# A decayed neighbour sum in a graph layer: both row groups of a step in one transpose bank, one mask and one carry; the second stream 6 ticks behind the first; x turned two tiles at a time

## The chip, the cores and the metric

The kernel runs on one core of a Trainium2 chip. The metric is device time in microseconds (us) of one execution. The kernel before takes 249.0 us (median of three runs, 245.91 to 249.66).

## What is computed

The input x is 4096 x 64, adj is a 4096 x 4096 matrix of zeros and ones (about one in a thousand is one), the weight 64 x 64 and the bias 64.

```python
h = jnp.maximum(_layernorm(x, axis=-1), 0.0)
support = h @ weight
mask = (adj != 0)
rank = jnp.cumsum(mask, axis=1)          # how many neighbours up to this column
deg  = rank[:, -1:]
k    = jnp.minimum(deg, 100.)
pos  = rank - (deg - k)
w    = mask * jnp.where(pos > 0, 0.5 ** (k - pos), 0.0)
x    = x + w @ support + bias
```

A neighbour's weight is one half to the power of the number of neighbours that follow it in its row. So the kernel walks through the columns from the last to the first and needs, at each block of columns, the count that the blocks to the right of it have left: this count is the carry.

## The kernel before

**Tiling.** The rows are four super-blocks of 1024 rows. Two streams work on two super-blocks each, one after the other: stream 0 (here A) and stream 1 (here B). The 1024 rows of a super-block are eight tiles of 128, in two groups g of four tiles (512 rows). The columns are cut into 32 blocks of 127 columns (`BC`) and a tail of 32: 33 steps for one super-block, 66 steps (`STEPS`) for a stream.

**One step of one group** (a unit; there are 264) is a round through three engines:
- `transpose`: four TensorE transposes of 128 x 128 (bf16 halves of the fp32 words of adj) into a PSUM bank `tr_ps`, 512 columns (L542);
- `mask`: VectorE compares the bank with zero and writes `mask_t` (L411). Row 0 of that tile is free for the carry;
- `count`: one TensorE matmul of the mask with a triangular matrix, 512 columns, into `cnt_ps` (L557), which has two banks for all units;
- `encode`: ScalarE takes the exponential of the counts and writes `wts`, the weights (L340);
- `carry`: VectorE reads the exponent field in row 0 of `wts` and writes it as a count into row 0 of the next step's mask (L422). The next `count` of this group waits for it;
- `product`: TensorE multiplies the weights with the block's 128 x 128 stationary matrix `sp` (fp32, high and low part of the support) and accumulates into `acc_ps` (L570). It comes `LAGS` steps later: 5 for A and 2 for B.

**Order.** A tick is one step of every stream at work. B starts `DELAY` = 14 ticks after A, so 14 ticks at the start hold A alone, 52 ticks hold both, and 14 ticks at the end hold B alone. A list `UNITS` gives the order of the units in a tick: A group 0, B group 0, A group 1, B group 1. For each unit TensorE issues the count of this unit, then the transposes for the same stream and group one step ahead (`following`), then one product. Units use the two transpose banks and the two count banks in turn. On VectorE a mask and a carry alternate.

**Columns.** adj is loaded by the SP queue in chunks of four blocks (2 MB) into `BUFS` = 5 buffers. The load into a buffer waits until its last block has been transposed.

**Norm work.** The layer norm, the transposition of h and the product with the weight are done in four sets e of 1024 rows and are threaded into the first 16 ticks by tables of tick numbers (`norm_work` on each engine): GpSimd subtracts the mean and scales (L263, L271, L275), TensorE turns the eight tiles of x with one fp32 transpose each (L511), ScalarE rectifies them into `h_t` (L354), TensorE makes 8 products of h with the weight (L519), ScalarE and VectorE split them into the high and low part (L361, L438). The products of the main walk need their set's part.

**Row end.** After 33 steps of a super-block ScalarE copies the accumulators (L382), TensorE turns them back (`turn`, L588, in two passes of four), VectorE adds x (L461), and the queue stores the rows. The stream's next super-block must not accumulate before that.

## Time and profile before

| | |
|---|---|
| median of three runs | 249.0 us (245.91 to 249.66) |
| profiled execution | 248.06 us |
| its span, first to last instruction | 246.2 us |
| TensorE matmul busy | 227.3 us (92%) |
| VectorE busy | 207.6 us (84%) |
| ScalarE busy | 195.6 us (79%) |
| GpSimd busy | 32.8 us (13%) |
| read from and written to memory | 68.32 MB and 1.05 MB, 282 GB/s over the span |
| granted TensorE clock, mean | 0.962 of full |

Busy shares are means over stages of different kinds: the start with the norm work, the long middle with both streams, and the end with B alone. The times of matmuls are modelled, and neighbouring ones overlap, so what a matmul costs its engine is read from the distance between the starts of neighbours rather than from its duration. The same holds for VectorE and ScalarE, where an operation can start a little before the one ahead of it has ended.

### The profile page before, as it was taken

The page shows a single profiled execution, that of the slowest core. Times are in us where ns is not written, and L with a number is a line of the kernel's source. Part 1 is how long each engine was busy: PE and PEld are TensorE (multiplying, and loading weights), DVE is VectorE, ACT ScalarE, POOL GpSimd, SP SyncE. Part 2 cuts the span into 40 slices and gives each one's busy share as a digit, 9 for nine tenths or more (in the row PEclk, how much of TensorE's full clock was granted, in tenths as well). Part 3 has the DMA queues.
Part 4 walks back from the last instruction along what each step waited for, and adds up shares of the span by engine and source line. Part 5 has one row for each costly group of instructions (what it writes and reads, how often), then busy time and mean ns, then how long its engine had stood idle before and what let it go on. Part 6 is the DMA issues. An engine that isn't in the chain of part 4 may idle for free.

```text
span 246.2 us, 5095 instructions
## 1 busy us (share of the span) xinstructions
PE 227.3 (92%) x1724; PEld 149.8 (61%) x1755; DVE 207.6 (84%) x547; ACT 195.6 (79%) x291; POOL 32.8 (13%) x80
## 2 busy tenths in 40 slices
PE   7465789889999999999999999999999999999995
PEld 2353576666666666666666666676666666567554
DVE  4658546656999999999989999989999999878881
ACT  3466646656999999999997999988999999867783
POOL 5554571960000000000000000000000000000000
PEclk9998867897999999999999999999999999999998
DMA  7999999903798999969999999996999999000101
GB/s 214 362 358 390 385 390 387 381 28 138 249 391 312 398 326 389 320 231 374 312 389 339 349 328 340 336 366 228 392 365 390 335 369 344 25 0 3 43 3 43
DMA packets 38376, 69.69 MB, mean 283 GB/s; under 512 B 2000, under 2 KB 33744, under 8 KB 38352
## 3 DMA queue, kind: packets, MB, share of 16 engines
q1 hardware_dynamic: 37984, 68.96, 77.5%
q10 hardware_dynamic: 368, 0.41, 0.5%
q8 instruction: 15, 0.25, 0.4%
q14 instruction: 9, 0.07, 0.1%
HBM read 68.32 MB, written 1.05 MB: 282 GB/s over the span
## 4 chain that ended last, share of the span: by engine, by line
PE 80%; ACT 7%; DVE 3%; DMA 3%; POOL 2%; issue 2%; SPq 1%; DVEq 0%; POOLq 0%
PE acc_ps L570 28%; PE tr_ps L542 24%; PE cnt_ps L557 21%; PE acc_ps L519 3%; ACT wts L340 3%; DMA adj_sb<-in_adj 3%; PE acc_ps L588 3%; ACT h_t L354 2%; DVE mask_t L422 1%; PE acc_ps L511 1%; POOL xc L275 1%; POOL xc L263 1%; POOL stat L271 1%; ACT scratch L382 1%; SPq L207 1%
## 5 line engine op out<-in xcount | busy, mean ns | idle before, releaser
L340 ACT ACTIVATE wts<-cnt_ps,offset 128x512 fp32r<-128x512 f32 x264 | 179.9, 687 | 41.2 <-PE cnt_ps L557 21.9
L570 PE MATMUL acc_ps<-wts,sp 128*128 128x512 f32 x264 | 125.2, 486 | 0.0
L411 DVE TENSOR_SCALAR mask_t<-tr_ps 128x512 bf16<-128x512 bf16 x256 | 107.5, 421 | 20.8 <-PE tr_ps L542 20.5
L422 DVE TENSOR_SCALAR mask_t<-wts 1x512 bf16<-1x512 int32 x248 | 102.3, 413 | 8.2 <-ACT wts L340 4.9
L542 PE MATMUL tr_ps<-ident_h,adj_sb 128*128 128x128 bf16 x1056 | 104.2, 223 | 4.9 <-DMA adj_sb<-in_adj 1.7
L542 PEld LDWEIGHTS tr_ps<-ident_h,adj_sb 128*128 128x128 bf16 x1056 | 83.2, 101 | 34.1 <-issue 3.4
L557 PE MATMUL cnt_ps<-mask_t,cnt_rest 128*128 128x512 bf16 x218 | 86.2, 396 | 6.2 <-DVE mask_t L422 4.5
L557 PEld LDWEIGHTS cnt_ps<-mask_t,cnt_rest 128*128 128x128 bf16 x248 | 24.4, 99 | 47.0 <-DVE mask_t L422 37.5
L570 PEld LDWEIGHTS acc_ps<-wts,sp 128*128 128x128 f32 x264 | 50.4, 195 | 0.4 <-ACT wts L340 0.3
L519 PE MATMUL acc_ps<-w_sb,h_t 64*128 64x64 f32 x64 | 8.7, 290 | 2.5 <-ACT h_t L354 2.5
L519 PEld LDWEIGHTS acc_ps<-w_sb,h_t 64*128 64x128 f32 x64 | 8.1, 201 | 3.5 <-ACT h_t L354 3.5
L354 ACT ACTIVATE h_t<-acc_ps 64x512 f32<-64x512 f32 x8 | 8.8, 1099 | 0.0
L588 PEld LDWEIGHTS acc_ps<-pair,scratch 128*128 128x128 f32 x64 | 8.2, 191 | 0.7 <-issue 0.5
L588 PE MATMUL acc_ps<-pair,scratch 128*128 128x64 f32 x64 | 8.0, 270 | 0.2 <-ACT scratch L382 0.2
L324 POOL TENSOR_TENSOR x_sb<-x_sb,bias_sb 128x128 f32<-128x128 f32 x16 | 7.4, 498 | 0.0
L271 POOL TENSOR_TENSOR stat<-stat,power 128x8 f32<-128x8 f32 x4 | 6.8, 1703 | 0.3
L275 POOL TENSOR_TENSOR xc<-xc,stat 128x128 f32<-128x128 f32 (+1 forms) x14 | 6.6, 498 | 0.3
L461 DVE TENSOR_TENSOR x_sb<-acc_ps,x_sb 128x256 f32<-128x256 f32 x8 | 3.3, 417 | 3.5 <-PE acc_ps L588 3.5
L347 ACT ACTIVATE scratch<-xc 128x512 f32<-128x512 f32 x4 | 2.5, 626 | 4.1 <-DVE xc L475 2.5
L502 PE MATMUL acc_ps<-mask_tail 128*128 128x512 bf16 x9 | 4.0, 631 | 1.5 <-DVE mask_tail L464 1.5
L511 PE MATMUL acc_ps<-ident,xc 128*64 128x128 f32 x32 | 5.2, 318 | 0.0
L263 POOL TENSOR_TENSOR xc<-x_sb,stat 128x128 f32<-128x128 f32 x12 | 5.0, 449 | 0.3
(52 smaller groups left out, 47.0 us busy)
## 6 DMA issues: line engine op xcount, KB each, us to landing
adj_sb<-in_adj SPq DMA_DIRECT2D x26, 2036.0 KB, 9.5
adj_sb<-in_adj SPq DMA_DIRECT2D x4, 2160.0 KB, 9.5
adj_sb<-in_adj SPq DMA_DIRECT2D x2, 1016.0 KB, 8.4
adj_sb<-in_adj SPq DMA_DIRECT2D x1, 1020.0 KB, 8.6
out_x<-x_sb SPq DMA_DIRECT2D x7, 128.0 KB, 1.7
x_sb<-in_x SPq DMA_DIRECT2D x3, 256.0 KB, 7.1
adj_sb<-in_adj SPq DMA_DIRECT2D x1, 512.0 KB, 4.5
adj_sb<-in_adj SPq DMA_DIRECT2D x1, 508.0 KB, 5.7
```

What stands on the lines that cost most here:

```text
L271: pool.tensor_tensor(stat[:, 3, e], stat[:, 2, e], power[:], ALU.pow).then_inc(root_ready, 1)
L275: pool.tensor_tensor(at, at, per_row(stat[:, 3, e, t:t + tiles], D), ALU.mult).then_inc(scaled[e], 1)
L340: act.activation(wts[st][g][:, j % SLOTS[st]], cnt_ps[:, i % 2], ACT.Exp, bias=offset[:, kind:kind + 1], scale=LN2).then_inc(wts_ready, 1)
L354: act.activation(h_t[:, q * ROWS:(q + 1) * ROWS].rearrange("d (p t) -> d t p", t=TILES)[:, h * GT:(h + 1) * GT], acc_ps[0:D, 2 + h].rearra ...
L411: dve.tensor_scalar(dst, tr_ps[i % 2][0:rows, 0:GR], 0.0, None, ALU.not_equal).then_inc(mask_ready, 1)
L422: dve.tensor_scalar(dst, wts[st][g][0:1, j % SLOTS[st]].bitcast(I32), CAP, 2.0 ** -23, ALU.min, ALU.mult).then_inc(carry_ready, 1)
L511: end = pe.transpose(acc_ps[0:D, 2 + h, t * P:(t + 1) * P], xc[:, e % 2, h * GT + t], ident[:])
L519: end = pe.matmul(acc_ps[:, 2, b * D:(b + 1) * D], h_t[:, at:at + P], w_sb[:], start=True, stop=True)
L542: end = pe.transpose(tr_ps[i % 2][:, t * P:(t + 1) * P], words[:, :, 1], ident_h[:])
L557: pe.matmul(cnt_ps[:, i % 2], weights[:], counts, start=True, stop=True).then_inc(counted, 1)
L570: end = pe.matmul(acc_ps[:, 2 * st + g], sp[:, BLOCKS - n], wts[st][g][:, j % SLOTS[st]], start=n == 0, stop=True, skip_group_check=True)
L588: end = pe.matmul(acc_ps[:, 2 * st + g, t * D:(t + 1) * D], scratch[:, g, t * P:(t + 1) * P], pair[:], start=True, stop=True)
```

## The change

- `ENTRIES` takes the place of `UNITS`: an entry is one step of one stream with both groups. One bank `tr_ps[st]` of 1024 columns holds the transposes of both groups, one for each stream. One mask operation covers all 1024 rows, and so does one carry operation, except in ticks with one stream alone, where the carry stays one operation for each group. Counts, encodes and products stay one for each group.
- `DELAY` is 6, so 6 ticks at each end hold one stream and 60 hold both (72 in all, where there were 80). `BUFS` is 4. `LAGS` is (5, 6), and in the ticks after A has no more steps both lags are worked off (`MADE`).
- In a tick with both streams TensorE issues for each group count, product, transposes; it was count, transposes, product. The transposes run two steps ahead instead of one, and their first instruction waits for the mask that last read the same bank, which stands on VectorE behind the carry of the entry ahead.
- In a tick with one stream TensorE issues both counts, then all products, then the transposes of both groups.
- x is turned with two tiles in one 128 x 128 transpose (four for a set, where there were eight). `h_t` keeps two sets with 32 columns of overlap, which VectorE copies (`overlap`), is cleared once (128 x 2112), and both halves are rectified one behind the other in one slot. The stages of the norm work stand in the first 18 entries. GpSimd centres set 2 before it scales set 1, and set 3 before it scales set 2. The weight is loaded twice (64 rows each).
- The last accumulator copy of group 1 goes from ScalarE to VectorE. A row of blocks is stored by one transfer instead of two, save the last.

```diff
-    BUFS = 5
-    DELAY = 14
-    LAGS = (5, 2)
+    BUFS = 4
+    DELAY = 6
+    NEAR = 4
+    LAGS = (5, 6)
...
         def following(i):
-            k, st, j, g = UNITS[i]
-            if j + 1 < STEPS:
-                yield AT[st, j + 1, g]
-            if st == 0 and k == DELAY - 1:
-                yield AT[1, 0, g]
+            k, st, j = ENTRIES[i]
+            if st == 0 and k <= NEAR:
+                yield AT[0, j + 1]
+            if (st or k >= NEAR) and j + 2 < STEPS:
+                yield AT[st, j + 2]
+            if st == 0 and k in (DELAY - 2, DELAY - 1):
+                yield AT[1, k - DELAY + 2]
...
+        for i, (k, st, j) in enumerate(ENTRIES):
+            for of in ((0, 1) if k >= STEPS else (st,)):
+                lag = max(1, LAGS[of] - max(0, k - STEPS + 1))
+                to = min(k - of * DELAY - lag, STEPS - 1)
+                while made[of] <= to and not (made[of] == to and to % ALL == 0 and to > 0):
+                    MADE[i].append((of, made[of]))
+                    made[of] += 1
...
             def mask(i):
-                dve.tensor_scalar(dst, tr_ps[i % 2][0:rows, 0:GR], 0.0, None, ALU.not_equal).then_inc(mask_ready, 1)
+                dve.tensor_scalar(dst, tr_ps[st][0:rows], 0.0, None, ALU.not_equal).then_inc(mask_ready, 1)
...
             def carry(i):
+                if alone(k):
+                    for g in range(2):
+                        dve.wait_ge(wts_ready, 2 * i + g + 1)
+                        dve.tensor_scalar(dst[:, group(g)], fields[:, group(g)], CAP, 2.0 ** -23, ALU.min, ALU.mult
+                                          ).then_inc(carry_ready, 1)
+                else:
+                    dve.wait_ge(wts_ready, 2 * i + 2)
+                    dve.tensor_scalar(dst, fields, CAP, 2.0 ** -23, ALU.min, ALU.mult).then_inc(carry_ready, 1)
...
-            def transpose(i):
-                if i >= 2:
-                    pe.wait_ge(mask_ready, i - 1)
+            def transpose(i, g):
+                if g == 0:
+                    if j:
+                        pe.wait_ge(mask_ready, AT[st, j - 1] + 1)
...
-                count(i)
-                for nxt in following(i):
-                    transpose(nxt)
-                products(st, j, g)
-                if k >= STEPS:
-                    products(0, k, g)
+                if alone(k):
+                    count(i, 0)
+                    count(i, 1)
+                    for g in range(2):
+                        products(i, g)
+                    for nxt in following(i):
+                        transpose(nxt, 0)
+                        transpose(nxt, 1)
+                else:
+                    for g in range(2):
+                        count(i, g)
+                        products(i, g)
+                        for nxt in following(i):
+                            transpose(nxt, g)
...
             def transpose_x(e):
-                        end = pe.transpose(acc_ps[0:D, 2 + h, t * P:(t + 1) * P], xc[:, e % 2, h * GT + t], ident[:])
+                    end = pe.transpose(acc_ps[:, 2, t // 2 * P:(t // 2 + 1) * P],
+                                       xc[:, e % 3, t:t + 2].rearrange("p t d -> p (t d)"), ident[:])
```

How the change moves instructions is seen best in the order that each engine gets. First TensorE in the middle of the program, where both streams are at work. This is before: `tr_ps0` and `tr_ps1` are the two transpose banks, `wts01` is stream 0, group 1, `mask_t1` is the mask of stream 1.

```order
L542 MATMUL tr_ps0<-ident_h,adj_sb 128x128 x4
L570 MATMUL acc_ps<-wts01,sp 128x512
L557 MATMUL cnt_ps<-mask_t1,cnt_rest 128x512
L542 MATMUL tr_ps1<-ident_h,adj_sb 128x128 x4
L570 MATMUL acc_ps<-wts11,sp 128x512
L557 MATMUL cnt_ps<-mask_t0,cnt_rest 128x512
L542 MATMUL tr_ps0<-ident_h,adj_sb 128x128 x4
```

And this is the same engine at such a place of the changed program, where `tr_ps1` and `wts1` belong to stream 1 with both groups.

```order
L628 MATMUL acc_ps<-wts1,sp 128x512
L599 MATMUL tr_ps1<-ident_h,adj_sb 128x128 x4
L615 MATMUL cnt_ps<-mask_t1,cnt_rest 128x512
L628 MATMUL acc_ps<-wts1,sp 128x512
L599 MATMUL tr_ps1<-ident_h,adj_sb 128x128 x4
L615 MATMUL cnt_ps<-mask_t0,cnt_rest 128x512
L628 MATMUL acc_ps<-wts0,sp 128x512
```

The product, which stood behind four transposes, now stands behind the count, and two units of one stream follow each other. On VectorE, at the same stage, the order before was this.

```order
L422 TENSOR_SCALAR mask_t1<-wts10 1x512
L411 TENSOR_SCALAR mask_t1<-tr_ps1 128x512
L422 TENSOR_SCALAR mask_t0<-wts01 1x512
L411 TENSOR_SCALAR mask_t0<-tr_ps0 128x512
L422 TENSOR_SCALAR mask_t1<-wts11 1x512
L411 TENSOR_SCALAR mask_t1<-tr_ps1 128x512
```

VectorE in the changed program, both streams at work:

```order
L462 TENSOR_SCALAR mask_t0<-wts0 1x1024
L444 TENSOR_SCALAR mask_t0<-tr_ps0 128x1024
L462 TENSOR_SCALAR mask_t1<-wts1 1x1024
L444 TENSOR_SCALAR mask_t1<-tr_ps1 128x1024
L462 TENSOR_SCALAR mask_t0<-wts0 1x1024
L444 TENSOR_SCALAR mask_t0<-tr_ps0 128x1024
```

There are half as many operations, each twice as wide, and the mask of a stream directly follows the carry of the same stream. The third place is TensorE at the end of the changed program, in the ticks that hold only stream 1; each count row is a new tick.

```order
L615 MATMUL cnt_ps<-mask_t,cnt_rest 128x512 x2
L628 MATMUL acc_ps<-wts,sp 128x512 x8
L599 MATMUL tr_ps<-ident_h,adj_sb 128x128 x8
L615 MATMUL cnt_ps<-mask_t,cnt_rest 128x512 x2
L628 MATMUL acc_ps<-wts,sp 128x512 x6
L599 MATMUL tr_ps<-ident_h,adj_sb 128x128 x8
L615 MATMUL cnt_ps<-mask_t,cnt_rest 128x512 x2
L628 MATMUL acc_ps<-wts,sp 128x512 x4
L638 MATMUL acc_ps<-pair,scratch 128x64 x8
L615 MATMUL cnt_ps<-mask_tail,cnt_tail 128x512 x2
```

Before, a tick in this stage held two or at most four products; now the first ones hold eight, and both passes of the turn stand in one place.

## Rows read from the trace of the kernel before

**Rows 1.** The page: busy time, share and instructions of each engine.
```profile
PE 227.3 (92%) x1724; PEld 149.8 (61%) x1755; DVE 207.6 (84%) x547; ACT 195.6 (79%) x291; POOL 32.8 (13%) x80
```
**Rows 2.** Windows, L340 alone: start:end, length, ACT busy (encodes), PEclk, DMA share, GB/s.
```profile
25.10:53.30 28.20, 10.74 (x16) 0.80 0.91 337
...
59.10:214.10 155.00, 139.42 (x205) 1.00 0.91 331
214.10:240.20 26.10, 18.71 (x28) 1.00 0.03 11
```
**Rows 3.** Windows: length, busy of PE, PEld, DVE, ACT, POOL; PEclk, DMA share, GB/s.
```profile
0.00:10.00 10.00, 6.16 (x28) 2.56 (x28) 5.46 (x14) 4.08 (x6) 6.64 (x25) 1.00 0.87 270
10.00:20.00 10.00, 6.50 (x58) 5.03 (x60) 5.58 (x14) 6.19 (x10) 3.75 (x11) 1.00 1.08 365
20.00:30.00 10.00, 7.15 (x48) 4.77 (x47) 7.22 (x17) 5.45 (x9) 6.07 (x12) 0.83 1.05 388
30.00:40.00 10.00, 8.71 (x46) 6.48 (x47) 5.96 (x14) 5.48 (x9) 5.29 (x11) 0.66 1.05 389
```
**Rows 4.** Timeline, both streams: start, us, what, [idle before it].
```profile
100.97 0.10 PEld L557 LDWEIGHTS cnt_ps<-mask_t,cnt_rest 128*128 128x128 bf16 x1 [0.15 <-DVE mask_t L422]
...
101.20 0.39 PE L542 MATMUL tr_ps<-ident_h,adj_sb 128*128 128x128 bf16 x4
101.22 0.40 DVE L422 TENSOR_SCALAR mask_t<-wts 1x512 bf16<-1x512 int32 x1
101.37 0.19 PEld L570 LDWEIGHTS acc_ps<-wts,sp 128*128 128x128 f32 x1
101.39 0.48 PE L570 MATMUL acc_ps<-wts,sp 128*128 128x512 f32 x1
101.62 0.43 DVE L411 TENSOR_SCALAR mask_t<-tr_ps 128x512 bf16<-128x512 bf16 x1
101.71 0.10 PEld L557 LDWEIGHTS cnt_ps<-mask_t,cnt_rest 128*128 128x128 bf16 x1 [0.15 <-DVE mask_t L422]
```
**Rows 5.** Timeline, just behind a stall of TensorE, with VectorE ahead of it.
```profile
65.02 0.40 DVE L422 TENSOR_SCALAR mask_t<-wts 1x512 bf16<-1x512 int32 x1
...
65.24 0.10 PEld L557 LDWEIGHTS cnt_ps<-mask_t,cnt_rest 128*128 128x128 bf16 x1 [0.15 <-issue]
...
65.35 0.41 DVE L411 TENSOR_SCALAR mask_t<-tr_ps 128x512 bf16<-128x512 bf16 x1
...
65.99 0.10 PEld L557 LDWEIGHTS cnt_ps<-mask_t,cnt_rest 128*128 128x128 bf16 x1 [0.15 <-issue]
```
**Rows 6.** Timeline, stream B alone, a unit with two products.
```profile
222.06 0.39 PE L557 MATMUL cnt_ps<-mask_t,cnt_rest 128*128 128x512 bf16 x1
...
222.49 0.70 PE L570 MATMUL acc_ps<-wts,sp 128*128 128x512 f32 x2
222.49 0.69 ACT L340 ACTIVATE wts<-cnt_ps,offset 128x512 fp32r<-128x512 f32 x1 [0.29 <-PE cnt_ps L557]
...
223.03 0.39 PE L557 MATMUL cnt_ps<-mask_t,cnt_rest 128*128 128x512 bf16 x1
...
223.29 0.41 DVE L422 TENSOR_SCALAR mask_t<-wts 1x512 bf16<-1x512 int32 x1
```
**Rows 7.** Groups of like instructions by form: busy us, mean ns of one, idle before.
```profile
L411 DVE TENSOR_SCALAR mask_t<-tr_ps 128x512 bf16<-128x512 bf16 x256 | 107.5, 421 | 20.8 <-PE tr_ps L542 20.5
...
L422 DVE TENSOR_SCALAR mask_t<-wts 1x512 bf16<-1x512 int32 x248 | 102.3, 413 | 8.2 <-ACT wts L340 4.9
...
L354 ACT ACTIVATE h_t<-acc_ps 64x512 f32<-64x512 f32 x8 | 8.8, 1099 | 0.0
L519 PE MATMUL acc_ps<-w_sb,h_t 64*128 64x64 f32 x64 | 8.7, 290 | 2.5 <-ACT h_t L354 2.5
...
L588 PE MATMUL acc_ps<-pair,scratch 128*128 128x64 f32 x64 | 8.0, 270 | 0.2 <-ACT scratch L382 0.2
...
L461 DVE TENSOR_TENSOR x_sb<-acc_ps,x_sb 128x256 f32<-128x256 f32 x8 | 3.3, 417 | 3.5 <-PE acc_ps L588 3.5
...
L442 DVE TENSOR_TENSOR sp<-acc_ps,sp 128x64 fp32r<-128x64 f32 x1 | 0.2, 214 | 0.0
```

More of the change, by code:

```diff
@@ L230, in _ @@
                 columns(i, c * CB, (c + 1) * CB).then_inc(adj_landed[i % BUFS], 16)
-            for row in [(0, 0, 1), (0, 1, 1)]:
-                store(*row)
+            for row in LAST:
+                if row not in stored and row != (1, 1):
+                    store(*row)
             q = super_of(1, 1)
@@ L303, in _ @@
             centre(1)
+            centre(2)
+            scale(1, 2)
             const(pool.memset(cnt_tail[:], -1.0))
@@ L332, in _, with encode @@
             act.activation(stat[:, 3, 3], stat[:, 3, 3], ACT.Exp).then_inc(warm_ready, 1)
-            act.dma_start(w_raw[:], weight[:, :]).then_inc(w_landed, 16)
-            def encode(i):
-                _, st, j, g = UNITS[i]
+            for h in range(2):
+                act.dma_start(w_raw[h * D:(h + 1) * D], weight[:, :]).then_inc(w_landed, 16)
+            def encode(i, g):
+                _, st, j = ENTRIES[i]
                 n = j % ALL
                 kind = 0 if n == 0 else 2 if n == BLOCKS else 1
-                act.wait_ge(counted, i + 1)
-                act.activation(wts[st][g][:, j % SLOTS[st]], cnt_ps[:, i % 2], ACT.Exp,
+                act.wait_ge(counted, 2 * i + g + 1)
+                act.activation(wts[st][:, j % SLOTS[st], group(g)], cnt_ps[:, g], ACT.Exp,
                                bias=offset[:, kind:kind + 1], scale=LN2).then_inc(wts_ready, 1)
@@ L549, in count @@
                     pe.wait_ge(mask_ready, i + 1)
-                    weights, counts = cnt_first, mask_t[st][:, 0, g]
+                    weights, counts = cnt_first, mask_t[st][:, 0]
                 else:
-                    pe.wait_ge(carry_ready, CARRIES[AT[st, j - 1, g] + 1])
-                    weights, counts = (cnt_tail, mask_tail[:, g]) if n == BLOCKS else (cnt_rest, mask_t[st][:, n % 2, g])
-                if i >= 2:
-                    pe.wait_ge(wts_ready, i - 1)
-                pe.matmul(cnt_ps[:, i % 2], weights[:], counts, start=True, stop=True).then_inc(counted, 1)
@@ L575, in products @@
-            def products(st, j, g):
-                late = j - LAGS[st] - 1
-                if 0 < late < STEPS and late % ALL == 0:
-                    product(st, late, g)
-                if 0 <= late + 1 < STEPS and (late + 1 == 0 or (late + 1) % ALL):
-                    product(st, late + 1, g)
+                    pe.wait_ge(carry_ready, CARRIES[st, j - 1, g])
+                    weights, counts = (cnt_tail, mask_tail) if n == BLOCKS else (cnt_rest, mask_t[st][:, n % 2])
+                if i:
+                    pe.wait_ge(wts_ready, 2 * i + g - 1)
@@ new lines, in count, with products @@
+                pe.matmul(cnt_ps[:, g], weights[:], counts[:, group(g)], start=True, stop=True).then_inc(counted, 1)
+            def products(i, g):
+                for st, j in MADE[i]:
+                    s, n = j // ALL, j % ALL
+                    if s == 0:
+                        if st == 0 and n % LB == 0:
+                            pe.wait_ge(parts_ready, n // LB + 1)
+                        elif n == 0:
+                            pe.wait_ge(parts_ready, SETS + 1)
+                    elif n == 0:
+                        pe.wait_ge(rows_summed[st][g], s)
+                    pe.wait_ge(wts_ready, 2 * AT[st, j] + g + 1)
+                    end = pe.matmul(acc_ps[:, 2 * st + g], sp[:, BLOCKS - n], wts[st][:, j % SLOTS[st], group(g)],
+                                    start=n == 0, stop=True, skip_group_check=True)
+                    if n == BLOCKS:
+                        end.then_inc(product_done[st][g], 1)
```

333 lines of the change are left out of this document (167 added, 166 removed).

## The prediction, made before the changed kernel ran

> **What bounds the kernel now.** I read the page first: TensorE's matmuls are busy for 92% of the span, VectorE for 84%, ScalarE for 79% [rows 1]. Three engines so close to full need a reading by stage. The windows with the encodes counted give it [rows 2]. From 59.1 to 214.1 us both streams run: 205 encodes, four in a tick, so 51 ticks in 155.0 us, 3.04 each. At the end one stream runs alone: 28 encodes, 14 ticks in 26.1 us, 1.86 each, although TensorE has only half the work of a tick there. At the start 8 ticks of stream A alone (16 encodes) take 28.2 us, 3.5 each, with the granted clock at a mean of 0.80, that is, partly at 1.2 instead of 2.4 GHz.
>
> The timeline says who holds a unit in the long stage [rows 4]. Count's weight load starts at 100.97 and the next one at 101.71: 0.74 us a unit, 2.98 a tick. The label there names VectorE's carry: it ends at 101.62, and the load comes 0.09 later. This looks like VectorE's doing. But a place just behind a stall shows otherwise [rows 5]: VectorE runs ahead there, its operations start only 0.33 apart (65.02, 65.35), the count waits for nothing that the profile knows ("issue"), and still the units are 0.75 apart (65.24, 65.99). So TensorE holds the pace and VectorE sits just under it.
>
> What fills 0.74 us? Three times 512 columns. From count to transposes is about 0.23, from there to the product 0.19, from the product to the next count 0.32 (101.39 to 101.71) [rows 4]. Where two products stand together, both and the step to the next count take 0.54 (222.49 to 223.03) [rows 6]; against 0.32 for one, the second costs 0.22. The first is 0.10 dearer. Its fp32 weights take 0.19 to load, and the load starts only 0.02 before the product, with short transposes ahead of it; the second one's load lies beside 512 columns that stream. I take this for the cause of the 0.10.
>
> **TensorE in the new order.** With the product behind the count, its load has the count's 0.22 to hide in. A unit is then 0.22 + 0.22 + 0.23 = 0.67 to 0.68, a tick 2.7. If the load isn't hidden, it stays at 0.74 and 2.98.
>
> **VectorE's wider operations.** No row shows 1024 columns. An operation of 256 fp32 columns takes 417 ns and one of 64 takes 214 [rows 7]: 1.06 ns a column and a fixed 146. Mask and carry take 421 and 413 for 512, so 275 above that fixed part, about half that rate. With 1024 columns they should take 0.146 + 0.55 = 0.70 us; starts that were 0.33 apart [rows 5] should be 0.61 apart. The bounds are 0.42 (width is free) and 0.84 (width costs like two operations, no gain). A tick needs four: 2.4 us, against 2.7 before. VectorE is no bound.
>
> By the formulas in "VectorE: DVE Perf Modes" of the Trainium skill (section on the fixed extra latency of SBUF-source operations), an estimate at its half rate is 0.66 for the mask and 0.59 for the carry; they give 0.39 for today's mask, where the trace has 0.42. They would make the tick about 0.15 shorter than the loop below.
>
> **A new wait.** The transposes of stream A now wait for the mask that last read A's bank, and that mask stands on VectorE behind A's carry, which waits for the encode of group 1. This closes a loop once a tick: count of group 1 to its encode 0.43 (222.06 to 222.49), encode to carry 0.80 (222.49 to 223.29) [rows 6], carry to mask 0.61, mask to its end 0.70 (both above), to the transposes 0.08 (like the carry's 0.09 [rows 4]), four transposes before the next count of group 1 0.2. Sum 2.82 us. What queues behind the waiting transposes is everything on TensorE: the second group's count, then stream B. The plain chain of a stream (counts 0.22 + 0.22 + 0.23 before group 1's, then 0.43 + 0.80 + 0.70 + 0.09) is 2.7. ScalarE needs four encodes at under 0.69. So a tick with both streams is 2.82, held by a loop of latencies, with TensorE at 2.7 right below. With the bounds for VectorE it is 2.7 (TensorE takes over) to 3.05. It was 2.98.
>
> **The start.** Ticks 0 to 5 follow much the same chain as now; a rectification of both halves in one slot and GpSimd's later start with set 1 cost a little, the earlier third load gives a little back. I take the first encode of tick 6 at 26.5 instead of 25.1 [rows 2]. In tick 6 the transposes run two steps ahead, so A's third chunk must be there, behind A's first two, B's first and x: 9.1 MB. The queues moved 2.7, 3.65 and 3.9 MB in the first three stretches of 10 us [rows 3], so it lands near 29 to 30. Tick 7 starts at 31.5. Ticks 7 to 11 are 5 x 2.82 = 14.1 us plus three sets of norm work. Each has two rectifications of 1.1 in one piece on ScalarE and 16 matmuls, 2.2 us in sum, on TensorE [rows 7], one behind the other; I take 3.2 a set after slack, 9.6. Turning x and stretches at the low clock add 1.8; now the clock is at 0.83 and 0.66 there [rows 3]. Bounds: nothing, and all five ticks with TensorE at half clock, 5.4 a tick, +13. Tick 12 then starts at 57.0.
>
> **The middle.** Ticks 12 to 65: 54 x 2.82 = 152.3. Two row ends fall in it. They cost 155.0 - 51 x 2.98 = 3.0 now, 1.5 each [rows 2]. A row's turn is 16 matmul instructions, 64 for four rows with 8.0 us busy [rows 7], 2.0 a row; they now come in one piece, with VectorE's two additions waiting behind it, so 2.3 each, 4.6. Tick 66 starts at 213.9.
>
> **The end.** Six ticks of B alone. Both lags are worked off there, so TensorE has 8, 8, 6, 4, 4 products at 0.22, two counts (0.44) and eight transposes (0.45): 2.65, 2.65, 2.2, 1.8 and, without transposes but with a turn of 2.0, 3.5. Sum 12.8, against 1.73 a tick for the bare chain (0.43 + 0.80 + 0.41 + 0.09). Now the first encode of the last tick comes some 0.9 before 240.2 [rows 2] and the span ends 6.9 later; one product less for each group and a copy on another engine save 0.4: 6.5. End 19.3, where 33.0 are spent now.
>
> **Sum.** 57.0 + 152.3 + 4.6 + 19.3 = 233.2 for the span, against 246.2. The profiled run took 248.06, 1.9 more than its span: 235.1. That run is 0.9 us under the median of 249.0, well inside the spread shown. I say 235. The gain is 13.7 at the end, about 0.16 for each tick with both streams, and what the start gives: 8 fewer ticks of A alone, much of it lost to the denser norm work.
>
> **Rivals.**
> - *TensorE takes over*, the mask's loop being shorter than read (VectorE's wide operations cheaper): 2.7 a tick, 59 ticks x 0.12 = 7 less: 228. For it: the loop's two longest new terms are extrapolated.
> - *The reorder gives nothing.* The 0.10 isn't the exposed load, TensorE stays at 2.98: 59 x 0.16 = 9.4 more, 244.5. The rows against it: the first of two products is dear and the second isn't [rows 6]. "TensorE: Matmul & The Clock Gate" in the Trainium skill (step-by-step section) says that the engine pulls weight loads ahead of running matmuls; by that rule alone the load would be hidden in both orders, and this rival would hold. In the trace the load begins 0.02 before its product, and the rule doesn't describe it.
> - *The transfers bound it.* A tick needs 2 x 1024 rows x 127 columns x 4 bytes = 1.04 MB; at 2.82 us that is 369 GB/s. The queue has shown 389 for 10 us [rows 3], which would allow 2.67. Between the release of a buffer and its need lie four to five ticks, over 11 us, so four buffers suffice if the rate holds. At 361 GB/s a tick is 2.88 and the time 239.
> - *Slower than before*, by the same mechanism: the queue drains between chunks since only four buffers are open. It decides below 340 GB/s (3.06 a tick, 249). At 331, the long stage's mean now [rows 2], it is 3.14 and 254. That mean is one of demand, not of ability, which speaks against it.
> - *The start costs more.* TensorE at 1.2 GHz through ticks 7 to 11: +13, 248. For it: the stage is full of waits, as now, and the clock is low now [rows 3].
>
> **Chances.** Forecast (2.75 to 2.9 a tick, own range 229 to 240) 0.55; TensorE takes over 0.17; transfers bind mildly 0.10; reorder gives nothing 0.08; dear start 0.06; slower by starved buffers 0.04. About 2%, 5 us, is what a measurement can tell from no change. Faster by over 2% (under 244.0) takes the first three and a part of the fourth: 0.84. Within 2%: 0.12. Slower: 0.04. The range 226 to 245 reaches over the bounds of the tick from 2.7 to 2.98 and leaves out the last cases.
>
> **What would show it.** Right: encodes four to 2.8 us in the middle; the product starts 0.22 behind the count and the unit is under 0.70 when nothing waits; TensorE's transposes wait for the mask, not for a transfer; VectorE's operations last 0.70 and it is busy for about 85% of the middle; loads land in under 10 us; six ticks at the end in about 14. Wrong: a product-to-transpose distance over 0.3; masks of 0.84; waits of transposes for adj beyond tick 10; tick 12 later than 62.

## The result and the profile after the change

The changed kernel takes 239.97 us (median of four runs, 238.76 to 241.23), the kernel before 249.33 beside it (four runs, 245.91 to 253.08). The ratio is 0.969, with a 95% interval of 0.9638 to 0.9743: faster by 3.1%. An execution over 1.5% above the fastest of its kernel counts as slow and stays out of this ratio, which puts the kernel before at 247.7 here, and without such executions its medians beside the three groups of experiments below are 247.9, 246.6 and 247.9. The forecast was 235, with a range of 226 to 245: 14 us below the 249.0 of before, where the two medians lie 9.4 apart and the ratio gives 7.7. The profiled execution took 238.76 us, its span 236.3.

First the page of the changed kernel: the busy times, against [rows 1].

```profile
PE 215.8 (91%) x1707; PEld 139.1 (59%) x1739; DVE 184.5 (78%) x303; ACT 192.2 (81%) x290; POOL 33.9 (14%) x80
```

VectorE has 244 operations fewer and is busy 23 us less. Next the windows with the encodes alone (L370 here): start and end, length, busy time and number of encodes, granted clock, share of the transfers, GB/s. They answer to [rows 2]: ticks 0 to 5 with A alone, ticks 12 and 13, ticks 14 to 65 with both streams, and the six ticks of B alone.

```profile
8.00:28.90 20.90, 7.82 (x12) 0.67 1.07 371
...
56.70:63.50 6.80, 5.47 (x9) 1.00 0.89 309
63.50:216.20 152.70, 142.67 (x209) 1.00 0.88 322
216.20:236.30 20.10, 7.76 (x12) 0.96 0.08 27
```

And one stretch without a row end or a starved transfer, cut from the first encode of tick 18 to that of tick 36: 72 encodes, and one that runs over the edge of the window.

```profile
74.84:125.48 50.64, 49.47 (x73) 1.00 1.00 365
```

50.64 / 18 = 2.81 us for a tick with both streams, where the forecast had 2.82 and the kernel before 2.98 in its steady timeline (3.04 with all that lies between). The same cut for the kernels of the experiments is used below. The groups that the change touched, with the mean of one operation in ns, against [rows 7]:

```profile
L462 DVE TENSOR_SCALAR mask_t<-wts 1x1024 bf16<-1x1024 int32 x114 | 78.8, 691 | 28.8 <-ACT wts L370 21.1
L444 DVE TENSOR_SCALAR mask_t<-tr_ps 128x1024 bf16<-128x1024 bf16 x128 | 86.2, 674 | 10.6 <-PE tr_ps L599 10.5
...
L388 ACT ACTIVATE h_t<-acc_ps 64x512 f32<-64x512 f32 x8 | 4.9, 618 | 0.1
```

The timeline of the steady stage, against [rows 4]: start, length, engine, line and instruction, and in brackets the idle time before it and what ended it.

```profile
69.31 0.68 DVE L462 TENSOR_SCALAR mask_t<-wts 1x1024 bf16<-1x1024 int32 x1
69.46 0.10 PEld L615 LDWEIGHTS cnt_ps<-mask_t,cnt_rest 128*128 128x128 bf16 x1
...
69.92 0.67 DVE L444 TENSOR_SCALAR mask_t<-tr_ps 128x1024 bf16<-128x1024 bf16 x1
...
70.15 0.10 PEld L615 LDWEIGHTS cnt_ps<-mask_t,cnt_rest 128*128 128x128 bf16 x1
...
70.72 0.68 DVE L462 TENSOR_SCALAR mask_t<-wts 1x1024 bf16<-1x1024 int32 x1
...
70.91 0.10 PEld L615 LDWEIGHTS cnt_ps<-mask_t,cnt_rest 128*128 128x128 bf16 x1
...
71.33 0.67 DVE L444 TENSOR_SCALAR mask_t<-tr_ps 128x1024 bf16<-128x1024 bf16 x1
...
71.59 0.10 PEld L615 LDWEIGHTS cnt_ps<-mask_t,cnt_rest 128*128 128x128 bf16 x1
...
72.09 0.23 PEld L599 LDWEIGHTS tr_ps<-ident_h,adj_sb 128*128 128x128 bf16 x4 [0.25 <-DVE mask_t L444]
...
72.28 0.10 PEld L615 LDWEIGHTS cnt_ps<-mask_t,cnt_rest 128*128 128x128 bf16 x1
```

Carry and mask start 69.92 - 69.31 = 0.61 apart. The units, from count to count, are 0.69 (69.46 to 70.15), 0.76, 0.68 and 0.69: the four-unit tick has a pace of about 0.69 and one unit is a little longer, where transposes wait for a mask. The loop of the forecast can be followed in these rows. The count of group 1 at 69.46 leads over its encode to the carry at 70.72, 1.26 later. The mask starts 0.61 after that and lasts 0.67, the transposes follow 0.09 behind its end, and the next count of group 1 comes 0.19 after them, at 72.28: 2.82 for the round. The waits summed over the run say the same:

```profile
PEld tr_ps L599 <- issue: 42.0, 154, 1.1
...
PEld tr_ps L599 <- DVE mask_t L444: 21.9, 77, 0.5
...
PEld tr_ps L599 <- DMA adj_sb<-in_adj: 3.8, 4, 1.7
```

These are idle times of the weight loader, most of them covered by a running matmul; only the part beyond that lengthens a tick. The last row holds four cases. Two matter: one of 1.69 at 30.5 us, in the start, and one of 1.42 in tick 51.

### The profile page after: what moved, and what is told of

Its sections match the earlier page's. It is cut to its first block, busy times and chain, and to the rows that moved or that the text cites. A ratio compares the mean times of both kernels' runs of the same rounds, so it can differ in the third digit from the quotient of the medians.

```text
span 236.3 us, 4697 instructions
## 1 busy us (share of the span) xinstructions
PE 215.8 (91%) x1707; PEld 139.1 (59%) x1739; DVE 184.5 (78%) x303; ACT 192.2 (81%) x290; POOL 33.9 (14%) x80
## 4 chain that ended last, share of the span: by engine, by line
PE 64%; DMA 13%; ACT 10%; SPq 5%; issue 3%; DVE 3%; another core or an unknown queue 1%; DVEq 0%; ACTq 0%
PE acc_ps L628 22%; PE tr_ps L599 21%; PE cnt_ps L615 18%; DMA adj_sb<-in_adj 13%; ACT wts L370 6%; SPq L236 3%; PE acc_ps L575 2%; SPq L225 2%; PE acc_ps L638 2%; ACT h_t L388 1%; DVE mask_t L462 1%; ACT scratch L416 1%; ACT sp L395 1%; DVE mask_t L444 1%
## 5 line engine op out<-in xcount | busy, mean ns | idle before, releaser
L370 ACT ACTIVATE wts<-cnt_ps,offset 128x512 fp32r<-128x512 f32 x264 | 179.4, 688 | 35.3 <-PE cnt_ps L615 25.6
L628 PE MATMUL acc_ps<-wts,sp 128*128 128x512 f32 x264 | 142.0, 557 | 2.0 <-DVE sp L481 1.0
L599 PEld LDWEIGHTS tr_ps<-ident_h,adj_sb 128*128 128x128 bf16 x1056 | 63.9, 101 | 69.5 <-issue 42.0
L462 DVE TENSOR_SCALAR mask_t<-wts 1x1024 bf16<-1x1024 int32 x114 | 78.8, 691 | 28.8 <-ACT wts L370 21.1
L444 DVE TENSOR_SCALAR mask_t<-tr_ps 128x1024 bf16<-128x1024 bf16 x128 | 86.2, 674 | 10.6 <-PE tr_ps L599 10.5
L615 PE MATMUL cnt_ps<-mask_t,cnt_rest 128*128 128x512 bf16 x219 | 83.6, 386 | 9.0 <-DVE mask_t L458 4.4
L458 DVE TENSOR_SCALAR mask_t<-wts 1x512 bf16<-1x512 int32 x20 | 8.0, 416 | 3.3 <-ACT wts L370 2.9
L575 PE MATMUL acc_ps<-w_sb,h_t 128*128 128x64 f32 x64 | 9.5, 312 | 0.0
L575 PEld LDWEIGHTS acc_ps<-w_sb,h_t 128*128 128x128 f32 x64 | 9.1, 227 | 0.0
L353 POOL TENSOR_TENSOR x_sb<-x_sb,bias_sb 128x128 f32<-128x128 f32 x16 | 8.5, 566 | 0.3 <-POOL pair L344 0.3
L388 ACT ACTIVATE h_t<-acc_ps 64x512 f32<-64x512 f32 x8 | 4.9, 618 | 0.1
## 6 DMA issues: line engine op xcount, KB each, us to landing
adj_sb<-in_adj SPq DMA_DIRECT2D x26, 2036.0 KB, 10.2
```

Source lines behind the costliest of these rows:

```text
L353: pool.tensor_tensor(at, at, bias_sb[:].unsqueeze(1).broadcast_to([P, 2, D]), ALU.add).then_inc(x_biased, 1)
L370: act.activation(wts[st][:, j % SLOTS[st], group(g)], cnt_ps[:, g], ACT.Exp, bias=offset[:, kind:kind + 1], scale=LN2).then_inc(wts_ready, 1)
L388: act.activation(h_t[half, e % 2, 0:ROWS].rearrange("d (p t h) -> d h p t", t=GT, h=2)[:, h], acc_ps[half, 2].rearrange("d (t p) -> d p t" ...
L444: dve.tensor_scalar(dst, tr_ps[st][0:rows], 0.0, None, ALU.not_equal).then_inc(mask_ready, 1)
L458: dve.tensor_scalar(dst[:, group(g)], fields[:, group(g)], CAP, 2.0 ** -23, ALU.min, ALU.mult).then_inc(carry_ready, 1)
L462: dve.tensor_scalar(dst, fields, CAP, 2.0 ** -23, ALU.min, ALU.mult).then_inc(carry_ready, 1)
```

## The experiments

Eleven kernels ran. Those of one group ran beside the same runs of the kernel before: 250.61 us (seven runs, 246.29 to 252.11) for the first four, 251.74 (six runs, 246.19 to 253.65) for the next four, and 247.89 (eleven runs, 245.08 to 251.29) for the last three. The ratios of the first four divide by 249.8, so the quotient with the 247.9 from above stands beside each. The changed kernel itself (239.97) ran in none of these groups, so differences from it of 1 or 2 us are read from the traces.

### The order alone, in the kernel before

```diff
                 count(i)
-                for nxt in following(i):
-                    transpose(nxt)
                 products(st, j, g)
                 if k >= STEPS:
                     products(0, k, g)
+                for nxt in following(i):
+                    transpose(nxt)
```

> The kernel before with one edit: TensorE issues the product ahead of the four transposes in every unit. Theory (the exposed fp32 weight load costs 0.10 us a unit, and TensorE holds the pace of the long stage): a unit falls from 0.745 to about 0.69, a tick with both streams from 2.98 to 2.75, the time from 249 to about 237. Rival 1 (weight loads are pulled ahead anyway): 249, a unit stays at 0.745. Rival 2 (VectorE really holds the pace, as the label of the wait says): a unit stays at 0.74 since its operations are as many and as long as before.

It took 240.52 us (239.58 to 241.63), ratio 0.9631 [0.9554, 0.9708] (0.970 with 247.9): as much as the whole change gives. About 237 were expected. The page, the windows of the stages with L340 alone, and the steady cut (tick 18 to 36) with the busy times of PE, PEld, DVE, ACT and POOL:

```profile
PE 218.3 (92%) x1755; PEld 139.7 (59%) x1755; DVE 199.4 (84%) x547; ACT 195.1 (82%) x291; POOL 32.8 (14%) x80
```

```profile
54.10:203.20 149.10, 141.43 (x208) 1.00 0.94 344
203.20:238.00 34.80, 19.42 (x29) 0.97 0.05 16
```

```profile
67.56:117.14 49.58, 49.58 (x433) 31.08 (x432) 49.17 (x144) 49.47 (x73) 0.00 (x0) 1.00 1.00 369
```

49.58 / 18 = 2.75 for a tick, 0.689 a unit. VectorE's operations are exactly those of before, 512 columns wide, 547 of them. So the steady 0.74 of before [rows 4] was not VectorE's, whatever its label said. Who holds the 0.689 can't be read from this row, since ScalarE is as full as TensorE in it; the kernel with the transposes together, below, tells them apart. The timeline of this kernel:

```profile
100.80 0.10 PEld L557 LDWEIGHTS cnt_ps<-mask_t,cnt_rest 128*128 128x128 bf16 x1
...
100.85 0.19 PEld L570 LDWEIGHTS acc_ps<-wts,sp 128*128 128x128 f32 x1
...
101.30 0.23 PEld L542 LDWEIGHTS tr_ps<-ident_h,adj_sb 128*128 128x128 bf16 x4 [0.26 <-issue]
...
101.49 0.10 PEld L557 LDWEIGHTS cnt_ps<-mask_t,cnt_rest 128*128 128x128 bf16 x1
```

The fp32 weights of the product load at 100.85, right behind those of the count, while the count's 512 columns stream. Before, they loaded behind four short transposes. Count and product together take 0.50 (100.80 to 101.30), the transposes 0.19. Per unit the move saves 0.744 - 0.689 = 0.055 us, half of the 0.10 that the prediction read. It had added up 0.67: 0.44 for count and product, which take 0.06 more, and 0.23 for the transposes, which take 0.04 less. That the load is what the order hides is read from these starts and from the second of two products [rows 6]; no run changed the load itself. For the stages, the kernel before cut in the same way, at its first encodes of tick 14 and of tick 66:

```profile
53.90:214.20 160.30, 141.90 (x208) 0.99 0.88 320
214.20:246.20 32.00, 19.33 (x28) 0.98 0.05 17
```

The start is the same (54.1 against 53.9), the 52 ticks of the middle are 11.2 shorter (160.3 to 149.1, 0.22 each as four units of 0.055), and the end is 2.8 longer (32.0 to 34.8), which is most of what is missing to the 237. In a tick of B alone the transposes now stand behind the products: the first such tick takes 2.86 instead of 2.43, and one where no product of A is left 1.83 instead of 1.69. That the next mask comes later there is the likely reason; no run shows it.

### The change with the order of before

```diff
                         count(i, g)
-                        products(i, g)
                         for nxt in following(i):
                             transpose(nxt, g)
+                        products(i, g)
```

> The changed kernel with the old order on TensorE in ticks with both streams: count, transposes, product for each group. Theory: the load is exposed again, 0.10 us for each of four units, against a loop that leaves 0.06 free: a tick of 2.98 instead of 2.81, about 10 us more, 250. Rival (loop of latencies alone sets the tick, TensorE has room): the transposes come earlier, so 240 or less.

It took 253.57 us (252.3 to 255.29), ratio 1.0156 [1.0073, 1.024] (1.023 with 247.9): everything else in the change, without the order, makes the kernel slower. Expected were ticks of 2.98 and 250, and the cut from tick 18 to 36 shows more:

```profile
77.49:133.35 55.86, 49.55 (x72) 1.00 0.91 330
```

55.86 / 18 = 3.10. The reason is in the weight loads:

```profile
83.24 0.10 PEld L615 LDWEIGHTS cnt_ps<-mask_t,cnt_rest 128*128 128x128 bf16 x1
83.53 0.23 PEld L599 LDWEIGHTS tr_ps<-ident_h,adj_sb 128*128 128x128 bf16 x4 [0.20 <-DVE mask_t L444]
83.72 0.19 PEld L628 LDWEIGHTS acc_ps<-wts,sp 128*128 128x128 f32 x1
84.06 0.10 PEld L615 LDWEIGHTS cnt_ps<-mask_t,cnt_rest 128*128 128x128 bf16 x1
```

The transposes of group 0 wait for the mask, and now a product with its exposed load stands between them and the count of group 1, which closes the loop. By the prediction's own terms that is 2.82 + 0.32 (one product to the next count [rows 4]) = 3.14. So the two parts of the change are not two sums to be added: the long loop that the wide mask brings is cheap only with the product ahead of the wait.

### Mask ahead of the carry

```diff
-                carry(i)
+                if alone(k):
+                    carry(i)
                 for nxt in after:
                     mask(nxt)
+                if not alone(k):
+                    carry(i)
```

> The changed kernel with VectorE's mask of the step after next ahead of the carry instead of behind it, in ticks with both streams. Theory (loops of latencies sit right at the tick): transposes no longer wait for the mask behind the carry, but the carry starts at about 2.2 us of its entry instead of 1.9 and its chain (0.75 more to the next count) needs 2.94: a tick of 2.9 to 2.95, 6 to 8 us more, about 247. Rival (TensorE alone sets 2.81 and VectorE's order is of no matter): 240.

244.54 us (244.0 to 245.04), ratio 0.979 [0.9722, 0.9858] (0.986 with 247.9), where about 247 were expected. The same cut:

```profile
76.69:129.40 52.71, 49.46 (x73) 1.00 0.97 352
```

52.71 / 18 = 2.93, the tick as expected. The transposes' waits for the mask are gone, but now the counts wait for the carry: 51 times and 12.5 us in sum, where it was 6 times and 3.6 in the changed kernel. The carry stands behind the mask now, and the mask behind its transposes. The order carry, then mask is the better one of the two.

### Two narrow operations for each wide one

```diff
-                dve.tensor_scalar(dst, tr_ps[st][0:rows], 0.0, None, ALU.not_equal).then_inc(mask_ready, 1)
+                for g in range(2):
+                    end = dve.tensor_scalar(dst[:, group(g)], tr_ps[st][0:rows, group(g)], 0.0, None, ALU.not_equal)
+                end.then_inc(mask_ready, 1)
...
-                    dve.tensor_scalar(dst, fields, CAP, 2.0 ** -23, ALU.min, ALU.mult).then_inc(carry_ready, 1)
+                    for g in range(2):
+                        end = dve.tensor_scalar(dst[:, group(g)], fields[:, group(g)], CAP, 2.0 ** -23, ALU.min, ALU.mult)
+                    end.then_inc(carry_ready, 1)
```

> The changed kernel with each 1024-column mask, and each 1024-column carry of the ticks with both streams, made by two operations of 512, the rest as it is. Theory: starts 0.335 apart, so carry to mask 0.67 instead of 0.61 and mask to its end 0.75 instead of 0.67; the loop through the mask grows by 0.14 to about 2.93, 7 us more, about 247; VectorE's starts alone need 2.68 a tick. Rival (the wider operations are of no worth, all comes from the order on TensorE and from the shorter delay): 240.

245.67 us (244.49 to 245.96), ratio 0.9826 [0.974, 0.9911] (0.991 with 247.9), where about 247 and ticks of 2.93 were expected:

```profile
77.46:130.36 52.90, 49.47 (x73) 1.00 0.96 349
```

52.90 / 18 = 2.94 a tick, 0.13 above the changed kernel, 5.7 us in the median. The width does matter here, although VectorE had time to spare: the operations stand in the loop through mask and transposes. In the kernel with the order alone VectorE works with the same narrow operations and the tick is 2.75.

### Transposes of both groups together

```diff
                         products(i, g)
-                        for nxt in following(i):
-                            transpose(nxt, g)
+                    for nxt in following(i):
+                        transpose(nxt, 0)
+                        transpose(nxt, 1)
```

> The changed kernel; in ticks with both streams TensorE issues count and product of group 0, count and product of group 1, and then the eight transposes, so group 1's count no longer stands behind transposes that wait for a mask. Theory (the tick of 2.81 is a loop through that mask, with TensorE's own pace right below it): the tick falls to TensorE's own 2.75, which the kernel before has with the product moved; 59 ticks x 0.06, about 3.5 us less, 236 to 237. Rival (2.81 is what TensorE needs with these banks): 240.

237.55 us (236.56 to 238.44), below every run of the changed kernel, where 236 to 237 were expected. The cut, with all engines as above:

```profile
75.95:125.39 49.44, 49.44 (x433) 31.16 (x432) 45.50 (x71) 45.54 (x72) 0.00 (x0) 1.00 1.02 373
```

49.44 / 18 = 2.75. Count and product of group 1 now stand ahead of the wait, so the loop has slack and TensorE holds the pace, at exactly the 2.75 of the order alone. ScalarE was a rival for that number: an encode takes 0.687, and four make 2.75. But here the encodes start 0.58 and 0.79 apart in turn, they overlap, and ScalarE has 3.9 us idle in the cut, VectorE as much and TensorE none. So the loop through the mask costs 2.81 - 2.75 = 0.06 a tick, and TensorE's own floor is 2.75, not 2.7.

The time gains less than 59 ticks of 0.06. Ticks with norm work or a row end are 0.22 longer than in the changed kernel (tick 9 has 5.57 for 5.35, tick 45 4.76 for 4.54), and late chunks remain in ticks 51 and 55.

### A later store

The trace of the changed kernel shows one tick of 3.91 us, tick 51. The transposes that end it:

```profile
172.98 0.23 PEld L599 LDWEIGHTS tr_ps<-ident_h,adj_sb 128*128 128x128 bf16 x4 [1.42 <-DMA adj_sb<-in_adj]
```

They need a chunk that was issued at 159.36 and landed at 172.94. SP's queue (start, time over which the issues lie, and their count) shows why so late:

```profile
135.63 10.53 SPq L225 DMA_DIRECT2D adj_sb<-in_adj  x3
158.38 0.35 SPq L232 DMA_DIRECT2D out_x<-x_sb  x1
158.78 20.02 SPq L225 DMA_DIRECT2D adj_sb<-in_adj  x5
```

From 146.2 to 158.4 nothing is issued: the store of a finished row of blocks stands in the queue and waits for its sum, and loads whose buffers are free stand behind it. This edit asks that a row's last product lies ten entries back instead of four before its store enters the queue, which puts the store one chunk later:

```diff
-                        if at + 4 <= free and row not in stored:
+                        if at + 10 <= free and row not in stored:
```

> The changed kernel; the store of a finished row is issued one chunk later on the SP queue (its last product must lie 10 entries back instead of 4), so the queue does not stand before a row's sums while a buffer is free. Theory: the gap of 13 us between two chunk loads (145.6 to 158.8) goes, the late chunk that stops TensorE in tick 51 comes in time, 1 to 1.5 us less, 238.5 to 239. Rival (the stall of tick 51 comes from four buffers as such): 240.

238.60 us (237.39 to 240.69). The time overlaps with the changed kernel's; the trace is clear. Tick 51 is 2.82 long, and the waits for transfers are down from 3.8 to 1.0. Of that, 1.7 is behind tick 50 and the edit's; the rest lies before 31 us, where the edit changes nothing.

```profile
PEld tr_ps L599 <- DMA adj_sb<-in_adj: 1.0, 3, 0.5
```

Tick 51 gained 1.09 us, and the median 1.4.

### A fifth buffer

```diff
-    BUFS = 4
+    BUFS = 5
```

> The changed kernel with five buffers for adj instead of four. Theory (transfers do not bound the middle, apart from the late chunk of tick 51): ticks stay at 2.81, the stall of tick 51 goes, 238.5 to 239. Rival (transfers hold part of the tick, or of the start): ticks under 2.81 or the first 14 ticks shorter, 236 or less.

238.78 us (237.7 to 239.22). The waits for transfers:

```profile
PEld tr_ps L599 <- DMA adj_sb<-in_adj: 0.5, 1, 0.5
```

The gap in SP's queue is still there (146.9 to 159.1), but with a chunk more in reserve it starves nobody. Buffer and store are two cures for one thing; neither changes the steady tick (2.81).

### The second stream 14 ticks behind again

```diff
-    DELAY = 6
+    DELAY = 14
```

> The changed kernel with the second stream 14 ticks behind instead of 6. Ticks with both streams fall from 60 to 52 (8 x 2.81 = 22.5 less), but 8 more ticks of stream 1 alone at about 1.8 end it (14 to 15 more), and the norm work lies in ticks of stream 0 alone, as in the kernel before, where tick 14 starts near 54 instead of 63.6 in the changed one, so 8 more ticks at the start cost about what the denser start cost. Theory: the shorter delay is worth little, 237 to 243. Rival (it is what makes the changed kernel fast): 246 or more.

244.53 us (244.43 to 244.69), between the two expectations: 4.6 above the changed kernel. From its first encode of tick 66 on, it has 28 encodes left:

```profile
208.00:242.00 34.00, 17.89 (x28) 1.00 0.05 19
...
223.51:231.97 8.46, 6.33 (x10) 1.00 0.02 6
```

The second row holds five ticks of B alone, 8.46 / 5 = 1.69 each. The span ends at 242.4, so these take 34.4 us. The changed kernel spends 20.0 on its last 12, and 16 more at 2.81 for four are 11.2, together 31.2: the end with the short delay is 3.2 shorter. The start gives about as much: 20 steps of the two streams are done at 60.8 in the changed kernel and at 64.0 here. The spans differ by 6.1 and the medians by 4.6, since the profiled execution of the changed kernel is the fastest of its four. The tick of B alone is the size behind this. It is 1.69 here where no product of A is left, for two encodes that cost 1.41 in a tick with both streams. The saving is 0.28 for each such tick, not the 1.69. Over all eight that the long delay adds at the end it is 0.40 (14.4 us in sum), since two ticks are longer: 3.98 for 3.46 at a row end, and one of 2.04.

### The best of them, and the last step

The later store and the transposes together gave 236.28 us (six runs, 235.44 to 237.28), ratio 0.9541 [0.9497, 0.9585].

> The changed kernel with two edits together: transposes of both groups behind both products in ticks with both streams, and the store of a row issued one chunk later. Theory: both gains add up, 2.75 a tick and no late chunk in ticks 52 and 56: 1.0 to 1.5 us less than with the transposes alone, 236. Rival (transfers hold the tick of 2.75 at 379 GB/s, and late chunks come back elsewhere): 237.5.

Its waits for transfers are gone: ticks 51 and 55, 3.49 and 3.07 long with the transposes alone, are 2.75 in it. What was still left was the last tick with both streams. In the changed kernel it took 4.18 (212.18 to 216.37):

```profile
214.41 0.69 ACT L370 ACTIVATE wts<-cnt_ps,offset 128x512 fp32r<-128x512 f32 x1 [0.26 <-PE cnt_ps L615]
...
215.20 0.68 DVE L462 TENSOR_SCALAR mask_t<-wts 1x1024 bf16<-1x1024 int32 x1 [1.63 <-ACT wts L370]
215.81 0.67 DVE L444 TENSOR_SCALAR mask_t<-tr_ps 128x1024 bf16<-128x1024 bf16 x1
215.93 0.17 PEld L615 LDWEIGHTS cnt_ps<-mask_t,cnt_rest 128*128 128x128 bf16 x2 [1.27 <-DVE mask_t L462]
```

B's wide carry waits for the encode of group 1, and both counts of its next step wait for that carry. A has nothing more to do, so the chain lies bare: 1.27 us of idle TensorE. With the narrow carry already in this tick, group 0 goes ahead:

```diff
     def alone(k):
-        return k < DELAY or k >= STEPS
+        return k < DELAY or k >= STEPS - 1
```

> The kernel with transposes together and the later store, and in addition tick 65, the last with both streams, is treated like one with a stream alone: its carries are one operation for each group. Theory (the step from tick 65 to 66 costs 3.8 to 4.1 us since stream 1's chain has nothing to lie beside and goes through a carry of 1024 columns behind both encodes): the first count of tick 66 starts some 0.7 us earlier, 0.5 us less than without this edit, 235.5. Rival (that step is held by TensorE's products): no difference.

With all three edits: 235.66 us (six runs, 234.29 to 236.04), ratio 0.9507 [0.9465, 0.9548], the fastest kernel of the study. Its windows, cut at tick 51 and at tick 65:

```profile
171.84:174.59 2.75, 2.53 (x4) 1.00 1.04 380
210.28:213.25 2.97, 2.51 (x4) 1.00 0.00 0
```

The last full tick, 4.18 in the changed kernel and 3.78 with the first two edits, takes 2.97. A quarter of a microsecond of it comes back as a longer first tick alone, 3.00 instead of 2.74. So this edit gains 0.55 in the trace and 0.6 between the medians, whose runs overlap.

### Turning x costs twice

```diff
-                for t in range(0, TILES, 2):
+                for t in [t for t in range(0, TILES, 2) for _ in range(2)]:
```

The changed kernel with each transposition of x issued twice, as many as there were before.

> The changed kernel with each of the 16 fp32 transposes of x issued twice, so TensorE has as many as before the change. Theory: 16 x 0.11 = 1.8 us of TensorE, at most that, since part of it lies in waits of the start: 240.5 to 241.5, so turning two tiles at a time is worth 1 to 2 us. Rival (the start waits for the transfers and for ScalarE, and TensorE's work there is hidden): 240.

241.39 us (240.59 to 243.0), ratio 0.9754 [0.9688, 0.9819], as expected and 1.4 above the changed kernel with overlapping runs. The span is 2.8 longer. Sixteen more fp32 transposes explain a part at most, and a start that moves by a microsecond also moves which chunk is late, as tick 51 shows (3.05 here, 3.91 there) and tick 55 (3.68 here, 2.83 there). Turning two tiles at a time is worth about 1 us; more can't be said.

## Why the prediction came out as it did

**The pace, right in its holder, too large in its gain.** TensorE, not VectorE, held the unit. The order alone showed it: the same VectorE operations, 0.689 instead of 0.744. The exposed fp32 load as the reason fits all rows and is read, not tested by itself. The Trainium skill says in "TensorE: Matmul & The Clock Gate" (step-by-step section) that weight loads are pulled ahead of matmuls in flight when the row groups don't conflict or the load goes to the background weight buffer; if that hid every load, both orders would be equal. Measured are 0.055 us a unit between the orders, so they are not: the rows fit a load that hides behind a 512-column matmul and only in part behind short transposes. The term was mis-sized, 0.10 read and 0.055 measured, so the floor is 2.75 and not 2.7.

**The new loop, right.** Forecast 2.82, measured 2.81, with every term within 0.04 of its reading. VectorE's wide operations last 0.67 and 0.69 and start 0.61 apart, as extrapolated (0.70 and 0.61). The edit that takes group 1's count out of the loop brought 2.75. The alternative that the prediction set beside the loop, a tick about 0.15 shorter, was added up wrongly: 0.11 of it is the carry's duration, which isn't a term of the loop, and only the mask's 0.04 is.

**The start, right in sum and wrong inside.** Tick 6's first encode came at 29.07, forecast 26.5, and tick 7's at 33.32, forecast 31.5. A's third chunk came at 30.50, a little later than the 29 to 30 given. Two misses nearly cancel, by luck: the start before tick 6, 2.6 too short in the forecast, and the norm work behind it, too dear. Ticks 7 to 11 took

```profile
33.31:56.77 23.46, 13.11 (x20) 1.00 0.75 275
```

and 25.5 were forecast. The clock goes with both. Windows of 10 us, with the busy times of PE, PEld, DVE, ACT and POOL, then the clock, against [rows 3]:

```profile
10.00:20.00 10.00, 7.32 (x44) 5.82 (x45) 5.71 (x12) 5.03 (x8) 3.04 (x8) 0.67 1.08 360
20.00:30.00 10.00, 7.58 (x54) 5.41 (x54) 6.41 (x14) 4.56 (x8) 3.82 (x7) 0.67 1.05 387
30.00:40.00 10.00, 8.65 (x77) 6.18 (x79) 6.61 (x12) 7.75 (x14) 9.15 (x21) 1.00 1.05 387
```

The stretches at 1.2 GHz (a mean of 0.67 twice) lie almost wholly before tick 6; the forecast had set the low clock behind it, where [rows 3] showed it. From 30 us on, with two streams at work, the row has 2.4 GHz. That the clock alone made both misses was not tested. Rectification, taken at 1.1, lasted 0.62.

**The middle, 2.7 us too short, with three steps that failed.** From tick 12 to 66 it took 216.37 - 56.78 = 159.6, and 156.9 were forecast. Three places account for it, less what the row ends gave back (2.1 each instead of 2.3) and 54 ticks at 2.81 instead of 2.82.
- Tick 12 took 4.04 (56.78 to 60.82), 1.2 too much. The forecast let the norm work end with tick 11. In the trace a product of tick 12 waits for the last part of a set's `sp`, which stands behind wide operations on VectorE:

```profile
59.13 0.19 PEld L628 LDWEIGHTS acc_ps<-wts,sp 128*128 128x128 f32 x1 [1.29 <-DVE sp L481]
```

- Tick 51, 1.1 too much. "Four buffers suffice if the rate holds" looked at rates alone. The rate held, up to 392 GB/s in this very tick. What failed is the queue: a store stood in it and waited, with the loads behind. The prediction had named SP's queue only as a matter of rate. A later store or a fifth buffer takes this away.
- Tick 65, 1.4 too much. The forecast gave the last tick with both streams the length of the others. The wide carry has no cover there, because A's next step is missing.

**The end, right.** 2.74, 2.74, 2.28, 2.10, 3.46 against 2.65, 2.65, 2.2, 1.8, 3.5, and 6.7 behind the last tick's first encode against 6.5: 20.0 to 19.3.

**The sum.** Start -0.2, middle +2.7, end +0.7 make the span 236.3 instead of 233.2, the parts being rounded. What lies around it is 2.4 instead of 1.9, and the median is 1.2 above the profiled run: 4.9 in all, from 235.1 to 240.0.

**What the prediction didn't see.** It forecast 13.7 at the end as gain. But the work of eight ticks alone moves to the middle, and the net is 0.28 to 0.40 a tick there, 3.2 at the end and 4.6 in all with the start (the delay of 14 put back). And it gave 244.5 for the case that the new order brings nothing. That isn't the price of the old order in the changed kernel, which no step of the prediction gave: 253.6, since the product lands in the loop, and slower than before. So the change as a whole rests on the reorder. The order alone does what the whole does (240.5 and 240.0; the intervals of the two ratios overlap). In the changed kernel the short delay gives 4.6 and the turned x about 1. The longer tick (54 x 0.06 = 3.2), the bare carry of tick 65 (1.4) and the late chunk (1.1) take 5.7 of that back. This balance is an estimate: it leaves out the dearer norm work, and the end of the kernel with the order alone.

**The signs.** VectorE's operations of 0.67 to 0.69, its busy share of 87% between 60.8 and 216.3 us (135.25 of 155.50), and the waits for the mask came as named. Some others did not. The product starts not 0.22 but 0.03 behind the count in the records (100.85 and 100.88 with the order alone), and the transposes start 0.43 behind the product, where over 0.3 was named as a sign of being wrong. Neighbouring matmuls overlap in the records, and only the distance over both can be used; 0.46 fits two matmuls at 0.23. Transposes did wait for adj beyond tick 10, for 1.42 in tick 51 and 0.31 in tick 54. And 2 MB chunks landed in 10.2 us (median) and not in under 10.

**The other rivals.** TensorE took over only once the loop was opened, and then gave 2.75. The reorder alone gave 0.055 a unit, so "the reorder gives nothing" is out. Transfers did not bind the steady stage: 365 GB/s were moved at 2.81 a tick and 373 at 2.75. The start stayed under the bound of 62.

## What to carry to other kernels

From this one case: where two orders of the same instructions are open, put the matmul with the dear weight load behind a long one, and put it ahead of any wait in its queue. Before operations are joined to widen them, look which wait then includes the other half, and look at the ticks where the cover is gone: the last one with both streams, and the first where a load stands behind a waiting store. A stage that is made shorter by overlap is worth the difference of the two paces, not its length.

## What the runs showed of the hardware

- A wait's label can name the wrong holder in a stage where two engines run at nearly the same pace. The carry of VectorE "ended" most waits in the 0.74 unit of before [rows 4], and with the same carries the unit is 0.689.
- The same rectification of 64 x 512 fp32 from PSUM took 1099 ns [rows 7] when it wrote every eighth element of `h_t` and read contiguous ones, and 618 ns when it wrote every second one and read with the stride of a tile. Nothing here tells the write's stride from the read's.
- ScalarE and VectorE start an operation before the one ahead has ended: encodes of 0.69 us stand down to 0.58 apart (transposes together), the wide mask starts 0.61 behind a carry of 0.68. A busy share of 99.8% (49.47 of 49.58 for ScalarE with the order alone) doesn't show that the engine sets the pace.
